# Attention scores made as columns straight from the turned input, and the denominators' splits moved between the first units

**Profiler page.** How to read it: one execution, slowest core, us unless ns; L and a number is a source line. 1 busy time by engine, 2 the same in 40 slices (tenths; PEclk the granted TensorE clock), 3 DMA queues, 4 the chain that set the end, 5 groups by cost and what they waited for, 6 DMA issues and landing times.

```text
span 377.6 us, 6181 instructions; the slowest of 8 cores (370.3 to 377.6 us)
## 1 busy us (share of the span) xinstructions
PE 346.6 (92%) x2190; PEld 285.7 (76%) x2190; DVE 317.5 (84%) x553; ACT 257.9 (68%) x477; POOL 128.8 (34%) x115
## 2 busy tenths in 40 slices
PE   7999999959899779999768899999999999999993
PEld 7997799958889558885434678778888888888782
DVE  2787389998999999889958798889899998989752
ACT  1725276867888689998058367867887878878740
POOL 1341122799956769999210920000000000000000
PEclk9988999989999989999969999999999999999999
DMA  6966400002003015850462479997999999999801
GB/s 159 300 122 36 43 3 0 2 0 16 16 15 26 6 17 110 249 156 0 124 211 84 167 227 321 316 305 240 288 325 316 319 319 309 321 303 324 281 1 62
DMA packets 18134, 60.79 MB, mean 161 GB/s; under 512 B 4257, under 2 KB 6321, under 8 KB 18098
## 3 DMA queue, kind: packets, MB, share of 16 engines
q1 hardware_dynamic: 15986, 59.81, 53.0%
q0 software_dynamic: 2112, 0.52, 2.6%
HBM read 61.36 MB, written 0.54 MB: 164 GB/s over the span
## 4 chain that ended last, share of the span: by engine, by line
PE 37%; DVE 25%; DMA 13%; POOL 12%; issue 8%; ACT 3%; SPq 1%; DVEq 0%; ACTq 0%; POOLq 0%
DMA w_raw<-ffn_w 10%; POOL mask L1053 9%; PE bank L1310 8%; PE bank L1312 7%; PE bank L1311 7%; DVE uvf L572 4%; DMA xall<-x 3%; DVE uvr L595 3%; DVE up_lo L670 3%; DVE mask L617 2%; POOL uv L1060 2%; DVE mask L610 2%; DVE oh L778 2%; ACT up_hi L1132 2%; PE bank L1586 1%
## 5 line engine op out<-in xcount | busy, mean ns | idle before, releaser
L1053 POOL TENSOR_SCALAR mask<-s_bc,s_neg 128x256 uint8<-128x256 f32 x64 | 83.0, 1312 | 14.8 <-PE bank L1368 14.7
L670 DVE TENSOR_TENSOR up_lo<-w_raw,up_hi 128x1024 fp32r<-128x1024 f32 x62 | 77.1, 1244 | 13.1 <-ACT up_hi L1132 12.7
L1132 ACT CAST up_hi<-w_raw 128x1024 fp32r<-128x1024 f32 x64 | 67.6, 1056 | 24.4 <-DMA w_raw<-ffn_w 23.9
L1116 ACT ACTIVATE mask<-s_bc,s_big 128x256 fp8e5<-128x256 f32 x160 | 66.7, 496 | 0.7 <-DMA s_bc<-s_rows 0.6
L1368 PE MATMUL bank<-uv,mask 128*128 128x198 bf16 x512 | 55.7, 255 | 10.6 <-DVE mask L617 5.7
L1368 PEld LDWEIGHTS bank<-uv,mask 128*128 128x128 fp8e5 x512 | 46.0, 100 | 22.6 <-issue 6.7
L1310 PE MATMUL bank<-up_hi,Xe_hi 128*128 128x512 f32 x128 | 51.4, 401 | 2.0 <-DVE Xe_lo L785 1.8
L1312 PE MATMUL bank<-up_hi,Xe_lo 128*128 128x512 f32 x128 | 50.3, 393 | 0.0
L1311 PE MATMUL bank<-up_lo,Xe_hi 128*128 128x512 f32 x128 | 50.3, 393 | 0.0
L1133 ACT CAST dn_hi<-w_raw 128x512 fp32r<-128x512 f32 x64 | 39.9, 624 | 0.0
L673 DVE TENSOR_TENSOR dn_lo<-w_raw,dn_hi 128x512 fp32r<-128x512 f32 x56 | 38.2, 683 | 0.0
(11 more groups left out here) (203 smaller groups left out, 701.6 us busy)
## 6 DMA issues: line engine op xcount, KB each, us to landing
w_raw<-ffn_w SPq DMA_DIRECT2D x64, 768.0 KB, 6.7
xall<-x SPq DMA_DIRECT2D x4, 512.0 KB, 8.2
xall<-x SPq DMA_DIRECT2D x2, 1024.0 KB, 15.7
s_bc<-s_rows SPq DMA_DIRECT2D x16, 128.0 KB, 4.5
w_seqT<-W_seqT SPq DMA_DIRECT2D x1, 1024.0 KB, 11.9
w_out<-W_out SPq DMA_DIRECT2D x1, 1024.0 KB
adj<-adjT POOLq DMA_DIRECT2D x4, 128.0 KB, 7.4
acc<-x SPq DMA_DIRECT2D x1, 512.0 KB
```

What stands on the lines that cost most here:

```text
L670: nc.vector.tensor_tensor(ul, raw_at(u)[:, 0:WUP], uh.bitcast(F32), ALU.subtract).then_inc(up_lo_ok, 1)
L1053: nc.gpsimd.tensor_scalar(mask[:, n % RING, k, :].bitcast(U8), s1_bc[:, h % S1_RING, :], s2_neg[:, BJ * b + k, h:h + 1], float(ONE8), ALU. ...
L1116: last = nc.scalar.activation(mask[:, n % RING, k, :], s1_bc[:, h % S1_RING, :], ACT.Relu, scale=BIG, bias=s2_big[:, BJ * b + k, h:h + 1], ...
L1132: nc.scalar.copy(uh, raw_at(u)[:, 0:WUP]).then_inc(up_hi_ok, 1)
```

**Old kernel.**

- median of 3 runs: 379.42 us (379.0 to 379.82)
- profiled execution: 379.34 us; its span on the slowest core 377.6 us
- TensorE busy, matmuls: 346.6 us (92%)
- VectorE busy: 317.5 us (84%)
- ScalarE busy: 257.9 us (68%)
- GpSimd busy: 128.8 us (34%)
- chain that ended last: PE 37%, DVE 25%, DMA 13%, POOL 12%, issue 8%, ACT 3%
- mean granted clock of the cores: 0.965 to 0.977

**Reference program.**

```python
# x (2048, 512), 16 heads of 32
xl  = layernorm(x)
seq = (xl @ W_seq).reshape(N, H, DH)
score1 = einsum('nhd,d->hn', seq, a1)              # of the row
score2 = einsum('nhd,d->hn', seq, a2)              # of the column
scores = leaky_relu(score1[:, :, None] + score2[:, None, :], 0.2)
attn   = softmax(scores + (1 - adj)[None] * -65500.)
hidden = einsum('hij,jhd->ihd', attn, seq).reshape(N, 512)
x = x + elu(hidden @ W_out + b_out)
x = x + ffn(layernorm(x))                          # 8 experts, top 2
```

**Patch.** The scores are made with x as the stationary operand: for each of 16 tiles of tokens and each of 4 slices of the depth, one matmul moves the 64 columns of `w12` past `xT_hi` and one moves 32 columns past `xT_lo`. The result has one token per partition at once, eight tiles in each of two banks. The rows, their copies on ScalarE and the way back are gone. VectorE adds the two parts itself (`own_scores`, `column_half`). TensorE turns the last four tiles of x ahead of the weights. The exponents of the own rows move behind the first unit, and the splits of the denominators move by one unit, behind the products of the next one.

```diff
-            def score_rows(c):
-                ...
-                for k in range(KT):
-                    mm(rows[0:4 * H, :], w12[:, k], xT_hi[:, k, cs], start=(k == 0), stop=False, skip_group_check=True)
-                    last = mm(rows[0:2 * H, :], w12[:, k, 0], xT_lo[:, k, cs], start=False, stop=(k == KT - 1),
-                              skip_group_check=True)
-                last.then_inc(rows_ready, 1)
+            def scores(a, b):
+                pe.wait_ge(su_dve, SU_W12[0])
+                for t in range(a, b):
+                    pe.wait_ge(xl_ok, max(t, NT // 4 * 3 + t // (NT // 2)) + 1)
+                    o = slice(t * P, (t + 1) * P)
+                    both = scores_of(t, t + 1)[:, 0]
+                    for k in range(KT):
+                        mm(both, xT_hi[:, k, o], w12[:, k], start=(k == 0), stop=False, skip_group_check=True)
+                        last = mm(both[:, 0:2 * H], xT_lo[:, k, o], w12[:, k, 0], start=False, stop=(k == KT - 1),
+                                  skip_group_check=True)
+                last.then_inc(cols_ready, 1)
...
             score_columns()
+            turn_x(12, 16)
             turn_weights()
-            turn_x(12, 16)
-            score_rows(0)
-            own_columns()
-            score_rows(1)
-            own_rows_back()
-            for q in range(NQ):
-                if q >= 2:
-                    score_rows(q)
-                if q >= 1:
-                    all_columns(q - 1)
-            all_columns(NQ - 1).then_inc(cols_ready, 1)
+            scores(0, NT // 2)
+            scores(NT // 2, NT)
+            pe.wait_ge(ws_lo_ok, 2)
+            own_rows_back()
+            pe.wait_ge(ws_lo_ok, KT)
             project_tile(0, 0)
...
+            def column_half(i):
+                a, b = NT // 2 * i, NT // 2 * (i + 1)
+                dve.wait_ge(cols_ready, i + 1)
+                cols = scores_of(a, b)
+                step(nc.vector.tensor_tensor(s2[:, a:b, :], cols[:, :, 0:H], by_token(slice(a, b), H), ALU.mult))
+                SU_TAKEN[0] = step(nc.vector.tensor_tensor(s2c[:, a:b, :], cols[:, :, 2 * H:3 * H], by_token(slice(a, b), H), ALU.mult))
+                settle()
+                step(nc.vector.tensor_tensor(s2[:, a:b, :], s2[:, a:b, :], s2c[:, a:b, :], ALU.add))
...
             uv_make(0)
-            for n in range(UPH):
+            uv_rest(0)
+            row_exponents()
+            for n in range(1, UPH):
+                uv_make(n)
+                if n == 1:
+                    den_rests()
+                elif n == 2:
+                    den_lows()
+                elif n == 3:
+                    fix_adj()
                 uv_rest(n)
-                if n == 0:
-                    den_rests()
-                elif n == 1:
-                    den_lows()
-                if n == 1:
-                    fix_adj()
-                if n + 1 < UPH:
-                    uv_make(n + 1)
...
             for n in range(UPH):
+                if n == 1:
+                    act.wait_ge(su_dve, SU_COLS[0])
+                    nc.scalar.activation(row_a[:], y_lo[:], ACT.Exp, scale=0.8).then_inc(exp_ok, 1)
+                    nc.scalar.activation(row_c[:], y_hi[:], ACT.Exp, scale=-0.8).then_inc(exp_ok, 1)
                 uv_hi(n)
                 uv_mid(n)
-                if n == 0:
+                if n == 1:
+                    act.wait_ge(den_hi_ok, 2)
                     for s in range(2):
                         act.wait_ge(den_rest_ok, s + 1)
                         nc.scalar.copy(den_at(s, 1), upper(den[:, s])).then_inc(den_mid_ok, 1)
+                if n == 2:
+                    act.wait_ge(den_hi_ok, 2)
+                    for s in range(2):
+                        nc.scalar.copy(den_at(s, 0), den_hi[:, s]).then_inc(den_uv_ok, 1)
```

More of the change, by code:

```diff
@@ L114, in build @@
         row_c = keep("row_c", [P, RT, H], F32)
+        s1_own = keep("s1_own", [P, RT, H], F32)
+        y_hi = keep("y_hi", [P, RT, H], F32)
+        y_lo = keep("y_lo", [P, RT, H], F32)
         S = ExitStack()
@@ L142, in build @@
         w12 = keep("w12", [P, KT, 2, 2 * H], F32R, S)
-        s21T = keep("s21T", [2 * 2 * H, N], F32, S)
-        twice = keep("twice", [2 * 2 * H, 2 * H], F32, S)
         s2 = keep("s2", [P, NT, H], F32, S)
-        s1_own = keep("s1_own", [P, RT, H], F32, S)
+        s1_own_lo = keep("s1_own_lo", [P, RT, H], F32, S)
         most_here = keep("most_here", [P, H], F32, S)
@@ L151, in build @@
         s2c = keep("s2c", [P, NT, H], F32, S)
-        y_hi = keep("y_hi", [P, RT, H], F32, S)
-        y_lo = keep("y_lo", [P, RT, H], F32, S)
         bst0 = keep("bst0", [P, NT, 6], F32, S)
@@ L263, in build @@
         ws_lo_ok = sem("ws_lo_ok")
-        own_cols = sem("own_cols")
         own_turned = sem("own_turned")
@@ L267, in build @@
         most_turned = sem("most_turned")
-        rows_ready = sem("rows_ready")
-        rows_kept = sem("rows_kept")
         cols_ready = sem("cols_ready")
@@ L439, in rows_bank, with scores_of @@
             return bank[4 if n == 1 else 5]
+        def scores_of(a, b):
+            n = NT // 2
+            return bank[a // n][:].rearrange("p (t s) -> p t s", t=n)[:, a % n:a % n + b - a]
         def back_bank(t):
@@ L449, in build @@
         SU, SU_VAR = [0], [0] * 3
-        SU_W12, SU_TWICE, SU_OWN, SU_MOST, SU_DIAG, SU_S2C, SU_COLS = [0], [0], [0], [0], [0], [0], [0]
+        SU_W12, SU_OWN, SU_TAKEN, SU_MOST, SU_DIAG, SU_S2C, SU_COLS = [0], [0], [0], [0], [0], [0], [0]
         block = ctx.enter_context(nc.Block())
@@ L503, in score_weights, with weight_lows @@
                 SU_W12[0] = step(nc.vector.tensor_tensor(w12[:, :, 1, :], raw, w12[:, :, 0, :].bitcast(F32), ALU.subtract))
-            def weight_lows():
-                for k in range(KT):
+            def weight_lows(a, b):
+                for k in range(a, b):
                     dve.wait_ge(ws_hi_ok, k + 1)
@@ L516, in own_scores @@
             def own_scores():
-                dve.wait_ge(own_cols, 1)
-                cols = bank[7][:, 0:RT * 2 * H].rearrange("p (t s) -> p t s", t=RT)
-                SU_OWN[0] = step(nc.vector.tensor_tensor(s1_own[:], cols[:, :, H:2 * H], by_token(slice(0, RT), H), ALU.mult))
+                dve.wait_ge(cols_ready, 1)
+                cols = scores_of(0, RT)
+                step(nc.vector.tensor_tensor(s1_own[:], cols[:, :, H:2 * H], by_token(slice(0, RT), H), ALU.mult))
+                step(nc.vector.tensor_tensor(s1_own_lo[:], cols[:, :, 3 * H:4 * H], by_token(slice(0, RT), H), ALU.mult))
+                settle()
+                SU_OWN[0] = step(nc.vector.tensor_tensor(s1_own[:], s1_own[:], s1_own_lo[:], ALU.add))
+            def column_half(i):
[4 more added lines that the diff above has]
+                SU_TAKEN[0] = step(nc.vector.tensor_tensor(s2c[:, a:b, :], cols[:, :, 2 * H:3 * H], by_token(slice(a, b), H), ALU.mult))
+                settle()
+                step(nc.vector.tensor_tensor(s2[:, a:b, :], s2[:, a:b, :], s2c[:, a:b, :], ALU.add))
             def columns():
-                cols = bank[0][:].rearrange("p (t s) -> p t s", t=NT)
-                dve.wait_ge(cols_ready, 1)
-                step(nc.vector.tensor_tensor(s2[:], cols[:, :, 0:H], by_token(slice(0, NT), H), ALU.mult))
                 settle()
@@ L530, in columns @@
                 dve.wait_ge(most_turned, 1)
-                step(nc.vector.reduce_max(gmax[:], bank[1][0:H, 0:P], axis=AX.X))
+                step(nc.vector.reduce_max(gmax[:], bank[5][0:H, 0:P], axis=AX.X))
                 settle()
@@ L534, in columns, with row_exponents @@
                 dve.wait_ge(g_bc_ready, 1)
-                gb = bank[1][:, P:P + H].unsqueeze(1)
+                gb = bank[5][:, P:P + H].unsqueeze(1)
                 SU_S2C[0] = step(nc.vector.tensor_tensor(s2c[:], s2[:], gb.broadcast_to([P, NT, H]), ALU.subtract))
+                step(nc.vector.tensor_scalar(s2_big[:], s2[:], BIG, None, ALU.mult))
+            def row_exponents():
+                gb = bank[5][:, P:P + H].unsqueeze(1)
                 step(nc.vector.tensor_tensor(y_hi[:], s1_own[:], gb.broadcast_to([P, RT, H]), ALU.add))
@@ L541, in columns @@
                 SU_COLS[0] = step(nc.vector.tensor_scalar(y_hi[:], y_hi[:], 0.0, None, ALU.max))
-                step(nc.vector.tensor_scalar(s2_big[:], s2[:], BIG, None, ALU.mult))
             def value_factors():
@@ L868, in _ @@
                 nc.vector.tensor_scalar(a_blocks[:, s, :], own_head[:], a_in_col[:, s:s + 1], None, ALU.mult).then_inc(blocks_ok, 1)
-            SU_TWICE[0] = step(nc.vector.tensor_tensor(twice[:], ident[0:4 * H, 0:2 * H], ident[0:4 * H, 2 * H:4 * H], ALU.add))
             statistics(0, 4)
@@ L882, in _ @@
             variances(1, 4, 12)
-            weight_lows()
             lows(12, 16)
-            own_scores()
             statistics(12, 16)
             variances(2, 12, 16)
+            weight_lows(0, 2)
             inverse_root(3, 4, 16)
```

(37 more changed lines are left out.)

**Estimate beforehand.** The prediction saw two front stages as a chain the kernel waits for: TensorE's scores, then units paced by VectorE and GpSimd. +0.5 - 2.0 = -1.5 us gave 377.9 us, range 376.0 to 385.5.

**After the run.** Run time went up by 3.2%.

The kernel took 392.25 us (median of four runs) against 379.4 us. The ratio of the times is 1.0322, with a 95% interval of 1.0293 to 1.0351: slower by 3.2%, or 12.2 us. One of the four runs, at 405.27 us, fell in a slower state in which the cores of one die show a lower clock, and such runs stay in the medians given here but are left out of every ratio.

A forecast was written before the change was run, and what follows sets the result against it.

The forecast's parts named there:

- the term for the score stage: Score stage on TensorE: 128 matmuls at 0.09 to 0.12 us take 11.5 to 15.4 us, replacing 13.24 us: +0.3 us.
- +0.5 us at the first unit: Up to the first unit: score stage +0.3 us, VectorE's extra work about cancelling against the moved row exponents; +0.5 us taken.
- the other way: Score stage: 64 and 32 columns too thin, clock halves about 2 us in; kernel about 387 us, one chance in four.
- The price of the falling clock: Score stage, if the clock halves about 2 us into it: some 10 us more, kernel about 387 us.
- the 2 us from the splits of the denominators: Stage of units: two splits moved behind the next unit's products give back about 1 us each; -2.0 us by the fourth unit.
- The pace at full clock: Score stage on TensorE: 0.09 to 0.12 us a matmul, in the middle 13.5 us for 128 of them.
- a wait that the prediction had named without a price: Stage of units: the second split partly waits for ScalarE's copies instead; no size given.

**Why the prediction was wrong.**

The prediction was 377.9 us in a range of 376.0 to 385.5; the kernel took 392.25 us against 379.4 us before, 3.2% more.

**The main cause is TensorE's clock.** The new scores are 128 matmuls in a row that move only 64 or 32 columns each. In that run the granted clock fell from 1.00 to 0.50 (2.4 to 1.2 GHz) on all eight cores, though TensorE showed no idle time, and the pace went from 0.11 to 0.21 us a matmul: 22.2 us for the stage in place of 13.24. With every second matmul widened from 32 to 256 columns, and the same number of matmuls and weight loads, the clock stayed at 1.00 and the kernel took 380.33 us; with the same edit at 32 columns the clock was 0.50 and it took 392.21 us, beside 377.54 us for the kernel before. With the new scores, and the splits and row exponents put back as before, it took 392.3 us. The Trainium skill, "TensorE: Matmul & The Clock Gate", section "What's actually happening", ties the clock to how busy TensorE has been recently, and names idleness as what lowers it. Here the trace does not agree with the second: by the profile's busy time, 3.00 of every 3.00 us, nothing was idle when the clock fell. The measurement decides.

**The step that failed was the term for the score stage.** The prediction took +0.3 us there, for 128 matmuls at 0.09 to 0.12 us each, and +0.5 us at the first unit; the first unit came 9.7 us later on the slowest core and 10.0 us later in the mean of the eight. The term took for granted that the clock stays full with 64 and 32 columns, for which it had no run of that length; with the clock fallen the stage cost 9 us, and not 0.3. It named the other way, the clock falling in the new stage, with 387 us and one chance in four, but its range ended below that, at 385.5. What it could read was divided. It looked at the slowest core of the kernel before, where a run of 32 matmuls of 8 columns had lost the clock; on four of the eight cores the same run, over in 3.64 us, had kept it. The matmuls of 32 columns that kept the clock came in bursts of at most 1.90 us between wide ones. The new stage was to last 13.5 us at full clock, several times as long as either, and no row showed so long a narrow run at full clock.

**The price of the falling clock was near for the stage, in part by luck.** The prediction had some 10 us more in the stage; it took 9 us more. But it had the clock fall about 2 us into the stage and a pace of 0.18 us from there; the clock fell 5.8 us in, and the pace was 0.21. The stage also began 2.0 us earlier than before, so it ended 7.0 us later. But the projections behind it, too, ran at 0.21 us a matmul in place of 0.12, and on the slowest core the first unit waited 1.29 us for them; from the end of the scores to the first unit it took 7.4 us in place of 4.7, and so the first unit came 9.7 us late. The kernel still took more than 387 us, for two reasons: the 2 us from the splits of the denominators did not come, and the slowest core, which sets the metric, stood 4.8 us above the mean of the cores in place of 2.8. That distance arose behind the first unit and not from the clock's coming back at different times; its cause is open.

**The pace at full clock was right.** It was put between 0.09 and 0.12 us; it is 0.11. But the middle of that range, 13.5 us for the stage, was too low: 128 x 0.111 = 14.2 us (an estimate from the pace before the clock fell), 1 us more than the old stage. With the clock held at 1.00 by 256 columns, the stage of 15 us and the moved splits together were still 0.6% slower than the kernel before. So even at full clock no run showed a gain; but that kernel also waited for the upper weights before its scores.

**The 2 us from the splits did not come.** That step put nothing down for the operations that moved with them. The splits themselves did shrink, from 2.45 to 0.75 us and from 3.70 to 2.51. But the row exponents were moved behind the first unit, into the shadow of GpSimd's operation, and one of theirs, 32 elements a partition from SBUF, was held there for 1.88 us where it takes 0.18; and the second split waited 1.15 us for ScalarE's copies, a wait that the prediction had named without a price. From the first unit to the end of the fifth it took 20.93 us in place of 21.15. With the splits and the row exponents moved on the old scores, the kernel took 376.85 us beside 377.54, no difference that can be measured; with the row exponents left in front, 375.95 us, ratio 0.9954 (0.9927 to 0.9981), and 19.41 us for the same stretch. The mechanism of the splits was right, then, and worth about 1.7 us, once nothing else is put in the same shadow. The Trainium skill, "SBUF — State Buffer", section "Who interferes with whom", says that VectorE and GpSimd share a pair of SBUF ports under an exclusive lock, for a tensor_scalar in a two-port mode as well as for operations with two SBUF inputs. The trace agrees with such a lock: VectorE's operation began 0.06 us after GpSimd's of 1.90 us and ended 0.04 us after it. That it ran in a two-port mode no row shows.

**What to carry to other kernels.**

Before long matmuls are traded for many short ones, cost them at half TensorE's clock as well as at full, and let the range reach that far. Look for a narrow run in the trace, on all cores and not only on the slowest, and ask whether it lasted as long as the new one will: here 32 narrow matmuls lost the clock on half of the cores, and 128 lost it on all. A busy TensorE is no protection. Ask also what runs behind the stage, since it inherits the clock: the projections went from 0.12 to 0.21 us each. When an operation is moved behind another to hide it, look at everything that moves with it: here a 0.18 us operation that became 1.88 us, with a wait of 1.15 us, took back what the splits had gained.

**What had not been expected of the hardware.**

- The clock fell with no gap in TensorE's work, at different times into the narrow run: 5.8 us in the profiled core of the change (4.9 to 6.0 on its eight cores), 4 us with wide matmuls added, 1.8 us (1.6 to 4.7) with the narrow low product replaced by another of 32 columns.
- The same 32 matmuls of 8 columns kept the clock on four cores of the kernel before and lost it, in them or just behind them, on the other four.
- One matmul of 512 columns behind every eight narrow ones did not keep the clock: it was 0.50 from 33 to 58 us, and the kernel took 393.52 us.
- A `tensor_scalar` of 128x32 elements, from SBUF to SBUF on VectorE, took 0.18 us alone and 1.88 us beside a 1.90 us operation of GpSimd, in each of the traces in which it stood behind the first unit, while a product with one operand in PSUM kept its 0.68 us beside such an operation.
